# Gated graph network in three streams: a rewritten order of the engines, and the relation product in 64-column tiles

**Profiler page.** The page is one execution under the profiler, slowest core; times in us unless marked ns, Lnnn a source line. Parts: engine busy times, 40 slices in busy tenths (PEclk is TensorE's granted clock), DMA queues, the critical chain, the costliest instruction groups (busy, mean ns, idle before and its releaser), DMA issues.

```text
span 1648.9 us, 28744 instructions
## 1 busy us (share of the span) xinstructions
PE 1532.7 (93%) x11149; PEld 1249.8 (76%) x11149; DVE 1081.0 (66%) x2438; ACT 871.8 (53%) x1568; POOL 278.3 (17%) x293
## 2 busy tenths in 40 slices
PE   7899999999999999999999999999999999999753
PEld 6687777878777787877878787787878778787652
DVE  4454758678585766858576685857668585776643
ACT  4444555555555555555555555555555555555432
POOL 4000111202021120202112021211202121120311
PEclk9899999999999999999999999999999999999785
DMA  4000000000000000000000000000000000000000
GB/s 139 1 14 1 14 2 1 26 1 26 0 25 0 0 25 0 25 0 25 0 0 25 0 25 0 25 0 0 25 0 25 0 25 0 0 13 1 14 14 13
DMA packets 20888, 22.00 MB, mean 13 GB/s; under 512 B 1552, under 2 KB 19728, under 8 KB 20848
## 3 DMA queue, kind: packets, MB, share of 16 engines
q1 hardware_dynamic: 20224, 21.04, 3.9%
q0 software_dynamic: 624, 0.40, 0.1%
HBM read 13.05 MB, written 8.39 MB: 13 GB/s over the span
## 4 chain that ended last, share of the span: by engine, by line
PE 72%; DVE 17%; ACT 7%; issue 3%; POOL 1%; DMA 0%; DVEq 0%; ACTq 0%; SPq 0%; POOLq 0%
PE psA L481 32%; PE psB L481 6%; PE psB L496 5%; PE psA L568 5%; PE psA L521 4%; PE psC L496 3%; DVE th L1047 3%; DVE h L1050 3%; DVE th L1044 3%; PE psB L629 3%; ACT vbd L910 2%; PE psB L587 2%; PE psC L742 2%; PE psB L640 2%; PE psC L481 2%
## 5 line engine op out<-in xcount | busy, mean ns | idle before, releaser
L1044 DVE TENSOR_TENSOR th<-th,h 128x512 f32<-128x512 f32 x96 | 66.0, 688 | 207.7 <-ACT th L836 207.7
L568 PE MATMUL psA<-tr,u5t 128*128 128x512 f32 x384 | 172.5, 592 | 0.0
L407 POOL TENSOR_TENSOR pre<-pre,y 128x512 f32<-128x512 f32 x32 | 41.8, 1324 | 683.5 <-DVE pre L1203 683.5
L836 ACT ACTIVATE th<-psA,bias_h 128x512 f32<-128x512 f32 x96 | 66.0, 688 | 148.2 <-PE psA L568 147.9
L568 PEld LDWEIGHTS psA<-tr,u5t 128*128 128x128 f32 x384 | 71.6, 189 | 71.7 <-issue 69.0
L816 ACT COPY tz<-psA 128x512 f32<-128x512 f32 x96 | 56.1, 584 | 95.0 <-PE psA L481 95.0
L1032 DVE SCALAR_TENSOR_TENSOR tr<-tr,h 128x512 f32<-128x512 f32 x96 | 65.1, 689 | 51.4 <-ACT tr L824 50.9
L521 PE MATMUL psA<-adjT_bd,h_tok 128*128 128x128 f32 x512 | 73.5, 304 | 26.4 <-ACT h_tok L849 26.4
L806 ACT CAST hh<-h 128x512 fp32r<-128x512 f32 x96 | 58.1, 624 | 75.2 <-DVE h L1050 75.2
L824 ACT ACTIVATE tr<-psA,bias_r 128x512 f32<-128x512 f32 x96 | 65.9, 687 | 52.0 <-PE psA L481 51.9
L481 PE MATMUL psA<-hh,u3h 128*128 128x512 f32 x192 | 81.4, 424 | 12.9 <-DVE al L1027 12.0
(11 more groups left out here) (239 smaller groups left out, 4578.3 us busy)
## 6 DMA issues: line engine op xcount, KB each, us to landing
x_in<-in_x_dram SPq DMA_DIRECT2D x16, 512.0 KB, 4.1
out_dram<-y SPq DMA_DIRECT2D x16, 512.0 KB, 3.0
probs<-in_L_gnn_w_w_dram SPq DMA_DIRECT2D x2, 512.0 KB, 6.4
y<-in_L_gnn_w_qkv_dram SPq DMA_DIRECT2D x2, 384.0 KB, 9.4
probsT<-in_L_gnn_u_w_dram SPq DMA_DIRECT2D x2, 256.0 KB, 6.4
probsT<-in_L_gnn_w_w_dram SPq DMA_DIRECT2D x1, 512.0 KB, 7.8
pre<-in_L_gnn_Wv_dram SPq DMA_DIRECT2D x1, 256.0 KB, 8.6
pre<-in_L_gnn_Wq_dram SPq DMA_DIRECT2D x1, 256.0 KB, 9.6
```

What stands on the lines that cost most here:

```text
L568: last = nc.tensor.matmul(dst, u5t[:, c, cols], rh[:, c, :], start=False, stop=(c == H - 1))
L836: nc.scalar.activation(th[:, f, :], psA[:, f, :], ACT.Tanh, bias=bias_h[:, f:f + 1]).then_inc(th_ready.s, 1)
L1044: TT(th[:, f, :], th[:, f, :], h[:, f, :], ALU.subtract).then_inc(d_ready.s, 1)
```

**Old kernel.**

| what | value |
|---|---|
| median of 3 runs | 1647.67 us (1646.66 to 1651.08) |
| profiled execution, its own time | 1650.75 us |
| its span | 1648.9 us |
| granted TensorE clock, mean | 0.971 |
| TensorE matmul busy | 1532.7 us (93%) |
| TensorE weight load busy | 1249.8 us (76%) |
| VectorE busy | 1081.0 us (66%) |
| ScalarE busy | 871.8 us (53%) |
| GpSimd busy | 278.3 us (17%) |
| chain that ended last | PE 72%, DVE 17%, ACT 7%, issue 3%, POOL 1% |
| TensorE idle until h_tok was copied (ScalarE) | 26.4 us |
| TensorE idle until h was updated (VectorE) | 12.8 us |
| TensorE idle until al was there (VectorE) | 12.0 us |

**Computes.**

```python
# x: (128, 64, 256), adj: (64, 64)
# layer A: three gated steps
for _ in range(3):
    a = adj @ h;  av = concat(a, a)
    z = sigmoid(av @ w3.T + w3_b + h @ u3.T + u3_b)
    r = sigmoid(av @ w4.T + w4_b + h @ u3.T + u3_b)
    hv = tanh(av @ w5.T + w5_b + (r * h) @ u5.T + u5_b)
    h = (1 - z) * h + z * hv
x = layernorm(x + h)                                   # y1
# layer B, first half: relations, no softmax
q, k, v = x @ Wq.T, x @ Wk.T, x @ Wv.T
rel = adj.T * (q @ k.T)
x = layernorm(x + (rel / norm(rel, axis=2)) @ v)       # y2
# layer B, second half: 8 heads masked by adj
o = softmax(mask(q @ k.T * scale)) @ v @ w_proj + b_proj
x = layernorm(x + o + layernorm(o) * gamma + beta)     # y3
# layer C: graph attention
h = x @ W;  e = leaky_relu(h @ a1 + (h @ a2).T) * adj
x = layernorm(x + elu(softmax(e) @ h + beta * h))      # y4
```

**Modification.** All engines follow a new ORDER. The four scores chunks stand together, ahead of the third step's gates; the last product of values and the projection into h3 stand between turn_h of the second step and the third neighbours' product; attend stands between neighbours and gate_u of the first step; mix3 follows turn_h instead of preceding it. The relation product is no longer taken for 128 by 128 tiles in three fp32r parts, of which the mask kept the two diagonal blocks, but for each graph alone in F32; it needs the whole yT, which GpSimd adds from its parts, and the whole tT, which ScalarE copies. The values product and the norm column are taken for each graph, alternating between them, and the loop of attend has the graph innermost.

```diff
 ORDER = [
-    ("B", "scores", 2, 1), ("A", "neighbours", 2, 1), ("B", "scores", 3, 1), ("A", "gate_u", 2, 1),
-    ("B", "softmax", 0, 1), ("A", "gate_r", 2, 1), ("A", "gate_z", 2, 1), ("C", "turn_att", 0, 1),
-    ("A", "gate_w", 2, 1), ("A", "gate_v", 2, 1), ("B", "softmax", 1, 1), ("C", "mix3", 0, 1),
-    ("B", "turn_probs", 0, 1), ("A", "update", 2, 1), ("A", "turn_h", 2, 1), ("C", "elu", 0, 1),
-    ("B", "attend", 0, 1), ("B", "divide", 0, 1), ("A", "turn_x", 0, 0), ("A", "neighbours", 0, 0), ("P", "prep_gates", 0, 0),
-    ("A", "stats_x", 0, 1), ("C", "stats", 2, 1), ("C", "turn_c", 0, 0), ("A", "gate_u", 0, 0),
-    ("A", "gate_r", 0, 0), ("A", "normalise_x", 0, 1), ("A", "gate_z", 0, 0), ("B", "turn_y", 0, 0),
+    ("C", "turn_att", 0, 1), ("B", "softmax", 1, 1), ("B", "turn_probs", 0, 1), ("A", "update", 2, 1),
+    ("A", "turn_h", 2, 1), ("A", "stats_x", 0, 1), ("C", "mix3", 0, 1), ("A", "turn_x", 0, 0),
+    ("A", "neighbours", 0, 0), ("P", "prep_gates", 0, 0), ("C", "elu", 0, 1), ("B", "attend", 0, 1),
+    ("B", "divide", 0, 1), ("C", "stats", 2, 1), ("A", "gate_u", 0, 0), ("A", "gate_r", 0, 0),
+    ("A", "normalise_x", 0, 1), ("C", "turn_c", 0, 0), ("A", "gate_z", 0, 0), ("B", "turn_y", 0, 0),
     ("C", "normalise", 2, 1), ("C", "project", 0, 0), ("C", "stats", 0, 0), ("A", "gate_w", 0, 0),
-    ("A", "gate_v", 0, 0), ("P", "prep_b", 0, 0), ("A", "update", 0, 0), ("B", "products_t", 0, 0), ("C", "residual2", 0, 0),
-    ("A", "turn_h", 0, 0), ("P", "prep_b_low", 0, 0), ("B", "products_v", 0, 0), ("B", "relate", 0, 0), ("C", "stats", 1, 0),
-    ("A", "neighbours", 1, 0), ("B", "mix1", 0, 0), ("C", "normalise", 1, 0), ("B", "residual1", 0, 0),
-    ("A", "gate_u", 1, 0), ("B", "stats_y", 0, 0), ("A", "gate_r", 1, 0), ("C", "turn_c", 1, 0),
-    ("B", "normalise_y", 0, 0), ("A", "gate_z", 1, 0), ("P", "prep_c", 0, 0), ("C", "products_s", 0, 0), ("B", "turn_y", 1, 0),
-    ("A", "gate_w", 1, 0), ("C", "products_s2", 0, 0), ("B", "product_q", 0, 0), ("B", "product_k", 0, 0),
-    ("B", "product_v", 0, 0), ("A", "gate_v", 1, 0), ("C", "logits3", 0, 0), ("B", "scores", 0, 0),
-    ("A", "update", 1, 0), ("C", "products_h", 0, 0), ("B", "scores", 1, 0), ("C", "softmax3", 0, 0),
-    ("A", "turn_h", 1, 0), ("P", "prep_done", 0, 0),
+    ("A", "gate_v", 0, 0), ("P", "prep_b", 0, 0), ("A", "update", 0, 0), ("C", "residual2", 0, 0),
+    ("B", "products_t", 0, 0), ("B", "products_v", 0, 0), ("A", "turn_h", 0, 0), ("P", "prep_b_low", 0, 0),
+    ("B", "relate", 0, 0), ("A", "neighbours", 1, 0), ("B", "mix1", 0, 0), ("C", "stats", 1, 0),
+    ("B", "residual1", 0, 0), ("B", "stats_y", 0, 0), ("A", "gate_u", 1, 0), ("A", "gate_r", 1, 0),
+    ("C", "normalise", 1, 0), ("A", "gate_z", 1, 0), ("P", "prep_c", 0, 0), ("C", "turn_c", 1, 0),
+    ("B", "normalise_y", 0, 0), ("A", "gate_w", 1, 0), ("C", "products_s", 0, 0), ("B", "turn_y", 1, 0),
+    ("A", "gate_v", 1, 0), ("A", "update", 1, 0), ("C", "products_s2", 0, 0), ("C", "logits3", 0, 0),
+    ("B", "product_q", 0, 0), ("B", "product_k", 0, 0), ("A", "turn_h", 1, 0), ("P", "prep_done", 0, 0),
+    ("B", "product_v", 0, 0), ("C", "products_h", 0, 0), ("C", "softmax3", 0, 0), ("A", "neighbours", 2, 0),
+    ("B", "scores", 0, 0), ("B", "scores", 1, 0), ("B", "scores", 2, 0), ("B", "scores", 3, 0),
+    ("A", "gate_u", 2, 0), ("B", "softmax", 0, 0), ("A", "gate_r", 2, 0), ("A", "gate_z", 2, 0),
+    ("A", "gate_w", 2, 0), ("A", "gate_v", 2, 0),
...
+            def turn_y(g, n):
+                for f in range(H):
+                    pool.wait_ge(yTh_ready.s, yTh_ready.at(g, f + 1))
+                    pool.wait_ge(yTl_ready.s, yTl_ready.at(g, f + 1))
+                    if not first(g):
+                        pool.wait_ge(rel_ready.s, rel_ready.at(g - 1, 2))
+                    nc.gpsimd.tensor_tensor(yT[:, f, :], yTh[:, f, :].bitcast(F32), yTl[:, f, :].bitcast(F32), ALU.add
+                                            ).then_inc(yT_whole.s, 1)
...
             def relate(g, n):
 
-                pe.wait_ge(tTh_ready.s, tTh_ready.at(g, H))
-                pe.wait_ge(tTl_ready.s, tTl_ready.at(g, H))
-                for t in range(T):
-                    cols = slice(t * P, (t + 1) * P)
-                    n = 0
+                pe.wait_ge(tT_copied.s, tT_copied.at(g, H))
+                pe.wait_ge(yT_whole.s, yT_whole.at(g, H))
+                for t in range(T):
                     for c in range(H):
-                        for y_, t_ in ((yTh, tTh), (yTh, tTl), (yTl, tTh)):
-                            last = nc.tensor.matmul(tok(pair1)[:, t, 0:P], y_[:, c, cols], t_[:, c, cols],
-                                                    start=n == 0, stop=n == 3 * H - 1)
-                            n += 1
+                        for b in range(2):
+                            cols = slice(t * P + b * N, t * P + (b + 1) * N)
+                            last = nc.tensor.matmul(tok(pair1)[b * N:(b + 1) * N, t, 0:N], yT[:, c, cols], tT[:, c, cols],
+                                                    start=c == 0, stop=c == H - 1)
                     if t % 2 == 1:
                         last.then_inc(rel_ready.s, 1)
 
             def mix1(g, n):
-                for k in range(2):
-                    pe.wait_ge(v1_copied.s, v1_copied.at(g, 2))
-                    pe.wait_ge(relw_ready.s, relw_ready.at(g, k + 1))
-                    for t in (2 * k, 2 * k + 1):
-                        last = nc.tensor.matmul(tok(pair0)[:, t, :], relw[:, t, :], v1[:, t, :], start=True, stop=True)
-                    last.then_inc(mix1_ready.s, 1)
-                for t in range(T):
-                    pe.wait_ge(relsq_ready.s, relsq_ready.at(g, t // 2 + 1))
-                    last = nc.tensor.matmul(pair1[:, 0, t:t + 1], relsq[:, t, :], ones_col[:, :], start=True, stop=True)
-                last.then_inc(norm2_ready.s, 1)
+
+                pe.wait_ge(v1_copied.s, v1_copied.at(g, 2))
+                pe.wait_ge(relw_ready.s, relw_ready.at(g, 2))
+                pe.sem_inc(passed_pe.s, 1)
+                for half in range(2):
+                    for j in range(2):
+                        for b in (half, 1 - half):
+                            t = 2 * ((b + half) % 2) + j
+                            rows = slice(b * N, (b + 1) * N)
+                            last = nc.tensor.matmul(tok(pair0)[rows, t, :], relw[rows, t, :], v1[rows, t, :],
+                                                    start=True, stop=True)
+                            if half == 1 and j == 1:
+                                last.then_inc(mix1_ready.s, 1)
+                pe.wait_ge(relsq_ready.s, relsq_ready.at(g, 2))
+                pe.sem_inc(passed_pe.s, 1)
+                for t in range(T):
+                    for b in range(2):
+                        rows = slice(b * N, (b + 1) * N)
+                        last = nc.tensor.matmul(pair1[rows, b, t:t + 1], relsq[rows, t, :], ones_col[rows, :],
+                                                start=True, stop=True)
+                        if t == T - 1:
+                            last.then_inc(norm2_ready.s, 1)
...
             def attend(g, n):
                 pe.wait_ge(probT_copied.s, probT_copied.at(g, R))
                 for t in range(T):
-                    for b in range(2):
-                        for r in range(R):
+                    for r in range(R):
+                        for b in range(2):
                             last = nc.tensor.matmul(
                                 psB[b * N:(b + 1) * N, t, r * H * (HD + 1):(r + 1) * H * (HD + 1)],
...
             def products_t(g, n):
                 for f in range(H):
                     act.wait_ge(tT_ready.s, tT_ready.at(g, f + 1))
-                    nc.scalar.copy(tTh[:, f, :], pair1[:, f, :]).then_inc(tTh_ready.s, 1)
+                    nc.scalar.copy(tT[:, f, :], pair1[:, f, :]).then_inc(tT_copied.s, 1)
...
-            def products_t(g, n):
-                for f in range(H):
-                    dve.wait_ge(tTh_ready.s, tTh_ready.at(g, f + 1))
-                    TT(tTl[:, f, :], pair1[:, f, :], f32(tTh[:, f, :]), ALU.subtract).then_inc(tTl_ready.s, 1)
-
             def relate(g, n):
                 for k in range(2):
                     rows = slice(2 * k, 2 * k + 2)
                     dve.wait_ge(rel_ready.s, rel_ready.at(g, k + 1))
-                    TT(relw[:, rows, :], tok(pair1)[:, rows, 0:P],
-                       adj_bd[:, :].unsqueeze(1).to_broadcast([P, 2, P]), ALU.mult).then_inc(relw_ready.s, 1)
+                    TT(relw[:, rows, :], tok(pair1)[:, rows, 0:N],
+                       adj2[:, :].unsqueeze(1).to_broadcast([P, 2, N]), ALU.mult).then_inc(relw_ready.s, 1)
 
             def mix1(g, n):
-                dve.wait_ge(norm2_ready.s, norm2_ready.at(g, 1))
-                nc.vector.tensor_copy(norm2[:, :], pair1[:, 0, 0:T]).then_inc(norm2_copied.s, 1)
+                for b in range(2):
```

(24 more changed lines are left out.)

**Predicted.** TensorE, busy 93% of the span, was taken to bound the kernel. Products saving 2.0 us and the order a net 0.7 gave 2.7 us times 16 groups, 43 us off: 1605 us, range 1580 to 1635.

**Effect.** The kernel now needs 5.1% less time.

The kernel takes 1563.28 us (median of 4 runs, 1561.35 to 1564.67) where it took 1647.16 (median of 4 runs taken with them): ratio 0.9485, 95% interval 0.9466 to 0.9504. The forecast was 1605 us with a range of 1580 to 1635. The way was right and the size about half: 84 us came off, not 43.

What follows compares the result with a forecast made beforehand.

Steps and rivals of the forecast that it cites:

- The products: TensorE's relation, values, norm column and heads' products in their new form: together 2.0 us a group saved.
- The relation product: On TensorE, 2.63 us becomes 1.3 us as 32 records at about 40 ns each: 1.3 us a group saved.
- the heads' product: On TensorE, 64 records go from 42 ns to perhaps 36 ns each by alternating graphs: 0.4 us a group saved.
- The norm column: On TensorE, 0.95 us for 8 records becomes 0.65 for 16 half ones: 0.3 us a group saved.
- whatever is taken from TensorE comes off each group: TensorE, busy 93% of the span, bounds the kernel, so its savings count in each of 16 groups.
- The route to slower: Column halves on TensorE do not overlap: 2.9 us a group more, 1694 us; chance of slower 0.07.
- The order: New chunk order on all engines: waits removed less new idling given back, net 0.7 us a group saved.
- 1.76 us ahead of the third neighbours' product: TensorE's wait for h_tok there, 26.4 us over the run, goes since two full products now stand ahead.
- al ahead of the first step's gates: Most of TensorE's wait for al, 12.0 us in the table, goes: 0.6 us a group.
- the exponentials ahead of the last turn: The last turn_h of a group loses mix3 as cover on TensorE: 0.7 us more.
- 0.9 us ahead of the second neighbours' product: New TensorE idling: h_tok takes 2.2 us from the turn's end, covered only by the shortened relation product.
- VectorE's relief is off the path: Relieving VectorE of work was taken to lie off the path; no time was counted for it.

**Why the prediction was wrong, and what it had right.**

The main cause of the 84 us is the new order of the engines: it is worth 3.19 of the 5.35 us that a group lost, as soon as VectorE's subtractions for the relation product do not stand in its way, and the cheaper products are the other 2.16. With the new order and the old products the kernel took 1697.32 us, 3% more than before, as TensorE waited 2.90 us a group for the low part of tT, which VectorE made behind a residual. The change drops that low part. With the new order, the old products and the low part made ahead of the residual, the kernel took 1595.08 us and a group 93.31 (96.50 before, 91.15 with both halves of the change). With the new products in the old order it took 1633.36, 0.9% less than before. So the two halves do not add up: the products are worth 0.96 us a group in the old order and 2.16 in the new one. By kind of time, of the 5.35 us 3.06 are shorter records, 1.87 idle time of TensorE (3.16 to 1.29) and 0.42 its lower clock.

The products, forecast at 2.0 us a group: near: by distances between starts they lost 2.42 us, of which 2.16 came off a group in the new order. The relation product lost 1.55 us where 1.3 was forecast, the heads' product 0.62 where 0.4 was, and the values product kept its time (1.73 to 1.78). The norm column lost 0.30 where 0.3 was forecast, which is luck: it went from 0.81 to 0.51 us, and the forecast had 0.95, a length, and 0.65. The forecast also said that whatever is taken from TensorE comes off each group. In the old order it did not: the 0.62 us of the heads' product all turned into waiting for al, the low part of the first step's neighbours' product, which VectorE makes behind a queue of its own. In the new order they count: with the loop of the heads' product put back alone the kernel took 1572.36 us, 0.61 us a group more. The route to slower, that column halves would not overlap, did not come about: 32 records in 1.08 us are 34 ns each, a little under the 40 ns that the forecast took from the nearest product.

The order, forecast at 0.7 us a group: this is the step that failed, it is 3.19 us beside old products whose low part comes in time. It was wrong in three ways.

- The idle time was wrong on both sides. It fell by 1.87 us a group, not by 0.7. Gone are 1.76 us ahead of the third neighbours' product, as forecast, 0.86 for al ahead of the first step's gates, where 0.6 was forecast, and 0.24 ahead of a turn. Come up are 0.54 for al behind the third neighbours' product, which the forecast did not have, and 0.47 for the exponentials ahead of the last turn, where it had 0.7. Its 0.9 us ahead of the second neighbours' product did not come at all. The forecast took the 2.2 us between the end of a turn and the next neighbours' product as the latency of the turn, and so saw 0.9 us of new idling where only the shortened relation product covers it. But 1.2 us of that was ScalarE's queue: two copies of another stream and an exponential stood ahead of the h_tok copies. With the chunks of these moved back on ScalarE and VectorE alone, in the old order, the wait fell from 1.76 to 0.53 us (and came back elsewhere, ahead of the gate's tanh, so that this kernel took 1672.84 us). In the new order the copies are next in the queue; ahead of the second neighbours' product the relation product's 1.08 us just covers them, and no wait shows.
- What stands behind a wait was not priced. After the 1.76 us wait of the kernel before the granted clock fell to its lower level, 1.2 GHz, in two groups of eight, 0.42 us a group on average; in the kernel after it stays at 1.00 over eight groups. The rows on which the forecast rested had it in sight: in them the product behind the wait has a length of 2.88 us beside 2.00 for the same product of the step before.
- Gathering chunks also shortened the records themselves, from 92.92 to 92.01 us a group at full clock with the old products. The four runs of scores, made one, went from 1.81 to 1.59 us in groups at full clock. The rest is spread over many products and was not taken apart.

"VectorE's relief is off the path": this step failed too, and it hid how the change works. It held in the old order, where VectorE subtracted ahead of its residual and was done at 686.27 us, with the relation product due at 686.99. In the new order eight residual operations stand ahead of the subtractions. Put back in the kernel after, with the relation product waiting for them but nothing reading the result, the two subtractions, 1.28 us together, made it 1628.51 us, 65 us slower: TensorE waited 2.98 us a group ahead of the relation product and lost 1.71 us a group to the lower clock. With the old products and the subtractions made ahead of the residual the wait was gone. Of GpSimd the forecast was right: no wait for the whole yT shows.

The Trainium skill, page "TensorE: Matmul & The Clock Gate", Part 1, has two levels of that clock, 1.2 and 2.4 GHz, of which the lower follows idleness. The traces agree: the levels are 0.50 and 1.00 granted, and the lower one came behind waits of 1.76, 2.90 and 2.98 us.

The same skill's page "TensorEngine Tiling (Array Packing)", Key Properties, says that different tiles can run weight loads and matmuls in parallel. The trace agrees for the graphs' two halves: 16 records of the values product with half the rows and columns take 1.78 us where 8 full ones took 1.73.

What stays open: why the clock fell behind the 1.76 us wait in two groups of eight and not in all, and why a wait of 2.9 us cost 4.05 us a group of clock with the old products and 1.71 with the new.

**What to carry to other kernels.**

Where several streams share engines in a static order, price a new order and new arithmetic together: for every producer of the product that moved, read what stands ahead of it on its own engine in the new list and what covers it on the bounding engine. A short operation "off the path" is off it only in the order in which that was read; here 1.3 us of subtraction a group was worth 65 us of the run. And read a wait on the queue of the engine that ends it before taking it for a latency.

**What the runs showed of the hardware.**

- A wait cost TensorE more than its length. With the new order and the old products the granted clock was 0.50 for 6 us and more behind 2.90 us of idling, and the kernel lost 4.05 us a group to it; in the kernel before it fell behind 1.76 us of idling in two groups of eight.
- For matmuls with 128 rows and 64 columns of weights, the order of issue mattered: with the column halves alternating, 64 records of 66 columns took 2.03 us (32 ns each), with four of one half in a row 2.65 us (41 ns each).
- F32 products of 64 by 64 results for each graph were cheaper than three fp32r products of 128 by 128 of which half is masked: 32 records in 1.08 us against 24 in 2.63.
